# Mamba block and point-wise SDF network on 8 cores: the statistics of x1 move to ScalarE, two products of GpSimd change places, and one sum of TensorE moves behind another

## What was changed

VectorE's `bn_stats` of x1 goes for all tiles but the last. ScalarE's copy of x1 out of PSUM also sums it; two small copies make the mean and its negative, and a Square with that bias sums the squared deviations, into the places that `bn_aggr` reads; the counts are written once at the start. The last tile keeps `bn_stats`, now read from PSUM. GpSimd makes the B product for unit 5 ahead of the C product of unit 2, where it stood behind it. TensorE adds unit 5 after the sum of the softplus parts of a later tile, at the head of the next tile's list, where it stood right behind unit 4.

```diff
--- before.py
+++ after.py
@@ -114,7 +114,8 @@
 
         xr = [sb(f"xr{i}", [P, L])[:, :] for i in range(XR)]
         stats = sb("stats", [P, NT, 6])
-        stats1 = sb("stats1", [P, NT, 6])
+        stats1 = sb("stats1", [P, 3 * (NT - 1) + 6])
+        total, shift = sb("total", [P, 2]), sb("shift", [P, 2])
         mv, mv1 = sb("mv", [P, 2]), sb("mv1", [P, 2])
         dev, dev1 = sb("dev", [P, 1]), sb("dev1", [P, 1])
         vd, vd1 = sb("vd", [P, 1]), sb("vd1", [P, 1])
@@ -226,6 +227,7 @@
         s_ch, s_open, s_sk, s_sum = sem("s_Ch"), sem("s_sums_opened"), sem("s_skip_added"), sem("s_summed")
         s_lastch = sem("s_last_Ch")
         s_yg, s_o, s_res = sem("s_gated"), sem("s_projected"), sem("s_residual")
+        s_total, s_shift = sem("s_x1_summed"), sem("s_x1_mean")
 
         s_f1, s_f1l = sem("s_f1"), sem("s_f1_leaky")
         s_f2, s_f2l = sem("s_f2"), sem("s_f2_leaky")
@@ -622,6 +624,8 @@
             def layer0(i):
                 if i > 0 and real(i + 1):
                     sum_softplus(i + 1)
+                if real(i - 1):
+                    add_states(i - 1, 5)
                 if i == 0:
 
                     pe.wait_ge(s_dve1, 5)
@@ -666,7 +670,6 @@
                     replicate_b(i + 1, 0)
                 if real(i):
                     add_states(i, 4)
-                    add_states(i, 5)
 
             def first_layer(f, pair):
                 for j in (2 * pair, 2 * pair + 1):
@@ -769,7 +772,7 @@
             first_tiles()
             for i in range(NT):
                 layer0(i)
-            for m in (UNITS - 2, UNITS - 1):
+            for m in (UNITS - 3, UNITS - 2, UNITS - 1):
                 add_states(NT - 1, m)
             project_out(NT - 1)
             between()
@@ -878,6 +881,24 @@
             def keep_x1(n):
                 act.wait_ge(s_o, n + 1)
                 A(xr[ring(n)[0]], wk[:, 0, :], ACT.Copy).then_inc(s_res, 1)
+
+            def keep_and_sum_x1(n):
+                act.wait_ge(s_o, n + 1)
+                since(act, s_shift, 2 * (n - 1))
+                A(xr[ring(n)[0]], wk[:, 0, :], ACT.Copy, accum_out=total[:, n % 2:n % 2 + 1]).then_inc(s_res, 1)
+
+            def stats_of_x1(n):
+
+                act.wait_ge(s_res, n + 1)
+                since(act, s_st1, n - 1)
+                A(stats1[:, 3 * n + 1:3 * n + 2], total[:, n % 2:n % 2 + 1], ACT.Copy, scale=1.0 / L).then_inc(s_shift, 1)
+                A(shift[:, n % 2:n % 2 + 1], total[:, n % 2:n % 2 + 1], ACT.Copy, scale=-1.0 / L).then_inc(s_shift, 1)
+                act.wait_ge(s_shift, 2 * n + 2)
+                since(act, s_st1, n)
+
+                act.wait_ge(s_xn, min(n + 4, NT))
+                A(ln, xr[ring(n)[0]], ACT.Square, bias=shift[:, n % 2:n % 2 + 1],
+                  accum_out=stats1[:, 3 * n + 2:3 * n + 3]).then_inc(s_st1, 1)
 
             def decay(n, p):
                 half, g = unit(2 * p)
@@ -953,7 +974,8 @@
                         carry_taps(i + 2)
                         rstd(i + 2)
                     if p == 1 and real(i - 1):
-                        keep_x1(i - 1)
+                        keep_and_sum_x1(i - 1)
+                        stats_of_x1(i - 1)
 
             def first_layer(f, pair):
                 act.wait_ge(s_f1, 2 * (f - 1) + pair + 1)
@@ -967,6 +989,8 @@
                 A(f2[f % 2], first_ps(f, 0), ACT.Prelu, bias=bs2[:, :], alpha=SLOPE).then_inc(s_f2l, 1)
 
             def between():
+
+                act.wait_ge(s_st1, NT)
                 keep_x1(NT - 1)
                 act.wait_ge(s_gv1, 1)
                 A(lnv1[:, :], f_ps[:, 1:2], ACT.Ln, bias=epsc[:, :]).then_inc(s_lnv1, 1)
@@ -1062,9 +1086,11 @@
 
             def layer0(i):
                 for p in range(PAIRS):
+                    if real(i) and p == 1:
+                        times_odd_b(i, p + 1)
                     if real(i):
                         times_c(i, 2 * p)
-                    if real(i) and p < PAIRS - 1 and (i, p) != (0, 0):
+                    if real(i) and p < PAIRS - 1 and p != 1 and (i, p) != (0, 0):
                         times_odd_b(i, p + 1)
                     if real(i + 1) and p == PAIRS - 1:
                         times_odd_b(i + 1, 0)
@@ -1097,6 +1123,7 @@
                 dve.wait_ge(s_wp, W_POOL)
                 V.memset(zeros[:, :], 0.0)
                 V.memset(onec[:, :], 1.0)
+                V.memset(stats1[:, 0:3 * (NT - 1)], float(L))
                 V.memset(epsc[:, :], EPS).then_inc(s_dve0, 1)
                 win = w_x.rearrange("p (o n) -> p o n", o=1).to_broadcast([P, TAPS, 2 * P])
                 V.tensor_tensor(w_conv[:, :, :, :].rearrange("p k h n -> p k (h n)"), tapw, win, ALU.mult).then_inc(s_dve0, 1)
@@ -1237,9 +1264,9 @@
                 since(dve, s_o, n)
                 V.tensor_tensor(yo[:, half, :], y_ps, sz[n % ZR][:, half, :], ALU.mult).then_inc(s_yg, 1)
 
-            def stats_of_x1(n):
-                dve.wait_ge(s_res, n + 1)
-                V.bn_stats(stats1[:, n, :], xr[ring(n)[0]]).then_inc(s_st1, 1)
+            def stats_of_last_x1():
+                dve.wait_ge(s_o, NT)
+                V.bn_stats(stats1[:, 3 * (NT - 1):], wk[:, 0, :]).then_inc(s_st1, 1)
 
             def layer0(i):
                 if i == 0:
@@ -1265,8 +1292,6 @@
                 if real(i):
                     times_b(i, 2)
                     scan(i, 2)
-                if real(i - 1):
-                    stats_of_x1(i - 1)
                 if real(i):
                     scan_odd(i, 2)
 
@@ -1288,9 +1313,10 @@
             def between():
                 last_times_c()
                 gate(NT - 1, 1)
-                stats_of_x1(NT - 1)
+                dve.wait_ge(s_st1, NT - 1)
+                stats_of_last_x1()
                 dve.wait_ge(s_st1, NT)
-                V.bn_aggr(mv1[:, :], stats1[:, :, :]).then_inc(s_mv1, 1)
+                V.bn_aggr(mv1[:, :], stats1[:, :]).then_inc(s_mv1, 1)
                 dve.wait_ge(s_gm1, 1)
                 dve.wait_ge(s_mv1, 1)
                 V.tensor_copy(gm1[:, :], f_ps[:, 0:1]).then_inc(s_dev1, 1)
```

## What the kernel has to compute

```python
# x: (4, 128, 128, 128) = batch, channel, height, width, float32
x = x + layer0(group_norm(x))      # group_norm: 32 groups of 4 channels, over the whole image
x = x + layer1(group_norm(x))

def layer0(v):                     # 16384 steps along the image, 128 channels
    xn = layer_norm(v) * ln_w + ln_b
    xin, z = split(xn @ W_in.T)                        # 2 x 256
    u = silu(causal_conv(xin, 4 taps) + conv_b)
    dt, Bm, Cm = split(u @ W_xproj.T)                  # 8, 16, 16
    delta = softplus(dt @ W_dt.T + b_dt)
    h_t = exp(delta_t * A) * h_(t-1) + (delta_t * u_t) * B_t   # 256 x 16 states
    y_t = sum over the 16 states of h_t * C_t, + u_t * D
    return (y * silu(z)) @ W_out.T

def layer1(v):                     # 1x1 convolutions 128-64-32-16 with leaky ReLU, then for each of
    ...                            # 128 depths an MLP 17-32-32-16-1 with leaky ReLU and a sigmoid
```

## The kernel as it stood

| what | value |
|---|---|
| median of 3 runs | 2202.05 us (2196.97 to 2243.86) |
| the profiled execution: its time, its span | 2187.75 us, 2185.9 us |
| spans of the 8 cores | 2180.2 to 2185.9 us |
| busy: VectorE, TensorE, GpSimd, ScalarE | 1954.0, 1714.8, 1613.6, 1566.1 us |

### Profiler output for the unedited kernel

How to read it: one execution, slowest core, us unless ns; L and a number is a source line. 1 busy time by engine, 2 the same in 40 slices (tenths; PEclk the granted TensorE clock), 3 DMA queues, 4 the chain that set the end, 5 groups by cost and what they waited for, 6 DMA issues and landing times. The chain is left out here.

```text
span 2185.9 us, 29965 instructions; the slowest of 8 cores (2180.2 to 2185.9 us)
## 1 busy us (share of the span) xinstructions
PE 1714.8 (78%) x10650; PEld 511.5 (23%) x10650; DVE 1954.0 (89%) x1652; ACT 1566.1 (72%) x2315; POOL 1613.6 (74%) x434
## 2 busy tenths in 40 slices
PE   4677777777877787777777877777774699999997
PEld 1222222222222222222222222222221112221121
DVE  4599999999999999999999999999999677777773
ACT  1666677777777677677777767766764299999997
POOL 3399999999999999999999999999999200000000
PEclk9788888888889889898898888888886799999998
DMA  6656555566656566655566655656553311000001
GB/s 205 166 143 148 141 141 136 138 153 152 154 143 160 139 153 152 145 141 141 136 153 151 152 143 143 157 142 146 146 149 92 102 26 31 12 12 12 11 12 16
DMA packets 146724, 261.98 MB, mean 120 GB/s; under 512 B 21776, under 2 KB 22256, under 8 KB 146576
## 3 DMA queue, kind: packets, MB, share of 16 engines
q1 hardware_dynamic: 142208, 253.84, 47.4%
q0 software_dynamic: 3504, 5.89, 1.7%
q10 hardware_dynamic: 864, 0.34, 0.1%
HBM read 211.75 MB, written 48.23 MB: 119 GB/s over the span
## 5 line engine op out<-in xcount | busy, mean ns | idle before, releaser
L1047 POOL TENSOR_TENSOR arena<-arena 128x2048 f32<-128x2048 f32 x255 | 1060.8, 4177 | 41.3 <-DVE arena L1221 40.5
L903 ACT ACTIVATE ps<-arena,a_neg 128x512 f32<-128x512 f32 x512 | 346.4, 689 | 381.6 <-DVE arena L1221 381.5
L1230 DVE TENSOR_TENSOR_SCAN arena<-ps,carried,arena 128x512 f32<-128x512 f32 x512 | 612.2, 1254 | 0.0
L1221 DVE TENSOR_TENSOR_SCAN arena<-arena,carried,ps 128x512 f32<-128x512 f32 x508 | 606.8, 1253 | 0.0
L1061 POOL TENSOR_TENSOR arena<-arena 128x2048 f32<-128x2048 f32 x128 | 533.9, 4171 | 42.2 <-DMA arena<-du_d 42.2
L1320 DVE SCALAR_TENSOR_TENSOR arena<-arena,neg_p 128x2048 f32<-128x2048 f32 x128 | 299.1, 2350 | 95.2 <-PE ps L727 95.2
L582 PE MATMUL ps<-arena,sel 128*32 128x512 f32 x2048 | 278.5, 644 | 111.1 <-POOL arena L1047 55.5
L1076 POOL DMA_DIRECT2D out<-arena x16 | 13.9, 868 | 456.3 <-ACT arena L999 456.3
L892 ACT ACTIVATE arena<-arena,a_neg 128x512 f32<-128x512 f32 x512 | 326.4, 709 | 4.7 <-DMA arena<-delta_d 4.3
L1201 DVE TENSOR_TENSOR ps<-ps,arena 128x1024 f32<-128x1024 f32 x254 | 296.3, 1209 | 7.3 <-PE ps L566 7.3
L988 ACT ACTIVATE arena<-ps,b2t 128x1024 f32<-128x1024 f32 x256 | 273.2, 1130 | 23.3 <-PE ps L727 22.8
(11 more groups left out here) (152 smaller groups left out, 1553.6 us busy)
## 6 DMA issues: line engine op xcount, KB each, us to landing
arena<-du_d SPq DMA_DIRECT2D x252, 256.0 KB, 4.8
arena<-delta_d SPq DMA_DIRECT2D x252, 256.0 KB, 5.9
arena<-c_d SPq DMA_DIRECT2D x256, 128.0 KB, 4.5
arena<-b_d SPq DMA_DIRECT2D x256, 64.0 KB, 2.7
delta_d<-arena SPq DMA_DIRECT2D x32, 512.0 KB, 3.6
du_d<-arena SPq DMA_DIRECT2D x32, 512.0 KB, 4.4
arena<-in_x SPq DMA_DIRECT2D x16, 512.0 KB, 16.1
xr<-in_x SPq DMA_DIRECT2D x32, 256.0 KB, 2.6
```

Source lines behind the costliest of these rows:

```text
L903: A(four[:, e, :], drep[:, 4 * half + e, :], ACT.Exp, scale=a_neg[:, 4 * half + e, g:g + 1]).then_inc(s_dAo, 1)
L1047: nc.gpsimd.tensor_tensor(hc[at % CR], H[at % HR], c, ALU.mult).then_inc(s_ch, 1)
L1221: V.tensor_tensor_scan(H[2 * at % HR][:, e, :], dA[at % DR][:, e, :], four[:, e, :], carried[:, m, e:e + 1], ALU.mult, ALU.add).then_inc(s ...
L1230: V.tensor_tensor_scan(H[(2 * at + 1) % HR][:, e, :], four[:, e, :], dBu[at % BR][:, e, :], carried[:, m, e:e + 1], ALU.mult, ALU.add).the ...
```

## Timing with the edit

Run time stayed within half a per cent, up by 0.3%.

The changed kernel took 2204.77 us (median of 18 runs, 2202.51 to 2286.66), the kernel before 2197.76 us beside it (18 runs). The ratio is 1.003, with a 95% interval of 1.0020 to 1.0039: slower by some 7 us, where 2183 us was forecast. The medians are of all runs; those runs in which one half of the chip ran at a lower clock are left out of the ratios.

A forecast was written before the change was run, and what follows sets the result against it. The prediction took layer 0 to be bound by VectorE, with GpSimd close behind. From 2202.05 us it took 18.3 us for the statistics and 0.7 us for the last tile, giving 2183 us, between 2174 and 2200.

The forecast's parts named there:

- the 18.3 us: Layer 0, VectorE: without the statistics 0.59 us a tile leaves the binding list, 18.3 us over 31 tiles, if GpSimd can follow.
- VectorE waits for nothing but the copied delta: Layer 0, in a tile of some 50.9 us: VectorE's only wait is for the copied delta, 0.59 us.
- GpSimd would hold the tile in the old order: Layer 0: 50.0 us of products plus a 1.3 us wait fill GpSimd's tile; the swap was to remove the wait.
- ScalarE's added work is off the path: ScalarE before unit 5's decays: about 1.5 us of added work falls where it stood idle for 3.67 us.
- TensorE waited for ScalarE anyway: Ahead of the softplus sum TensorE waited 2.16 us, so moving unit 5's sum should leave VectorE's 0.59 us delta wait unchanged.
- the last tile's statistics from PSUM save a hop: Last tile: reading the statistics from PSUM saves a hop, under 1 us, entered as 0.7 us.
- The sum started from 2202.05 us: The forecast's whole arithmetic: 2202.05 us less 18.3 and 0.7 us gives 2183 us.
- The path named for a slower result: Next tile's start: normed tile 1.5 us late to VectorE, tile 0.9 us longer, kernel about 2230 us; no separate chance given.

## Afterwards

### Why the prediction was wrong

**The main cause.** The change was forecast at 2183 us and took 2204.77 us, 0.3% more than the kernel before. The 0.59 us that the statistics took from each tile of VectorE were not on the path that ends a tile. While VectorE ran the statistics and the four scans behind them, another chain ran beside: ScalarE's last decay, a table load (1.28 us) and a Silu, then TensorE's z and the replication of B for the last pair. It ended 5.1 us after the scans of unit 4, and VectorE, with the statistics still on it, came for B 5.29 us after them. Without the statistics VectorE is there after 4.7 us and waits. With the statistics moved alone, the waits for B grew from 7.3 to 23.8 us, and the kernel took 2200.29 us, ratio 0.9981 (0.9941 to 1.002): nothing. Once ScalarE's Silu and TensorE's replication of B were each put one place earlier, the same move of the statistics raised the waits for B only from 1.2 to 6.3 us and brought a gain (2183.2 us, ratio 0.9932, without it; 2173.9 us, ratio 0.9842, with it, on another chip; in the traces layer 0 became 7.8 us shorter). So it was the chain to B that kept the gain away. Not all of the 18.3 us came: VectorE then waited 7.6 us for the rstd of the normed tile, the next in line, besides the 6.3 us for B. The two places earlier were worth 0.7% by themselves, only in part by way of the waits for B: the wait for delta fell as well, from 10.9 to 3.4 us, with the granted clock of TensorE ahead of it at 0.85 in place of 0.77.

**What made it slower and not equal.** TensorE's sum of unit 5 was moved out of the gap ahead of the softplus sum. Alone, that move made layer 0 11 to 17 us longer in the traces (the time, ratio 1.0083, 1.003 to 1.0136, also holds some 14 us that four cores lost in layer 1, which the move does not touch). The idle time ahead of the softplus sum went from 51.6 to 88.5 us, its matmuls from 811 to 911 ns, and the granted clock from the sum to the copy of delta from 0.77 to 0.67; ScalarE's copy of delta reached VectorE later (waits of 17.0 in place of 10.9 us), and the waits for B grew as well (13.8 in place of 7.3 us). Both moves of order together, without the statistics, gave 1.0036 (1.0025 to 1.0047), as much as the whole change. The swap of GpSimd's products alone gave no difference, 0.9984 (0.9946 to 1.0022).

**Point by point.**

- That VectorE waits for nothing but the copied delta held for the tile that was read and nearly so for the rest: the view of waits had 7.3 us for B in 5 waits. The step that failed is the one after it, "0.59 us a tile leaves the binding list, over 31 tiles 18.3 us". A view of waits shows which chain came last; it doesn't show how close the next one is. The distance stood in the timeline: B ended at 936.52 us, VectorE took it at 936.68 us. The term of 18.3 us was worth nothing that could be measured.
- That GpSimd would hold the tile in the old order was wrong. Its 1.3 us of waiting in a tile were read as a cost beside its 50.0 us of products; they were its room. With the statistics moved and the old order kept it still waited 45 us for scans, and VectorE never waited for it. That the statistics alone bring next to nothing came true, but not for this reason. The swap of its two products bought nothing: alone 0.9984 (0.9946 to 1.0022).
- That ScalarE's added work is off the path held. The copy, the two small copies, the Square and the reads of the accumulator ran from 936.92 to 938.76 us in one tile, 1.8 us, of which the copy was there before (0.58 us); so 1.3 us were added, where 1.5 were forecast. ScalarE then still waited 2.40 us for VectorE's scan. ScalarE's busy time rose by 36.5 us.

```profile
936.92 0.57 ACT L888 ACTIVATE xr<-ps 128x512 f32<-128x512 f32 x1
937.39 0.19 ACT L888 ACTIVATION_READ_ACCUMULATOR xr<-ps 128x1 f32 x1
...
937.94 0.72 ACT L900 ACTIVATE arena<-xr,shift 128x512 f32<-128x512 f32 x1
938.57 0.19 ACT L900 ACTIVATION_READ_ACCUMULATOR arena<-xr,shift 128x1 f32 x1
...
941.16 0.69 ACT L924 ACTIVATE ps<-arena,a_neg 128x512 f32<-128x512 f32 x1 [2.40 <-DVE arena L1248]
```

- That TensorE waited for ScalarE anyway, so that the wait for delta should stay, was wrong. The matmuls of unit 5 ended in time either way, but TensorE stood idle longer without them and the sum then ran slower. That was treated as free because the wait was not TensorE's own limit.
- That the last tile's statistics from PSUM save a hop held: from the last gate to the aggregation of the statistics it was 4.98 us before and 4.43 us after, 0.55 us where 0.7 were put.
- The sum started from 2202.05 us, the median of three runs; beside the changed kernel the one before took 2197.76 us. Those 4.3 us made the forecast higher, so they hide a part of the miss.
- The path named for a slower result (unit 5's sum ahead of the replicated B and the centring, so that the normed tile comes late) was not it; no wait of note for the normed tile appears in the changed kernel. A slower result came from the same moved instruction, by way of the softplus sum.

### What to carry to other kernels

Before an instruction is taken off the busiest engine, look up when the next thing that engine needs was ready, in the same timeline: the gain of the removal ends there (here 0.16 us of 0.59). Shorten the chain that runs beside it first, or together with it; here two swaps of neighbours were worth 0.7%, and the removal, worth nothing before them, became worth some 8 us of layer 0. Idle time of an engine that waits for the busiest one, as GpSimd's 1.3 us a tile, can be room and not a cost. And work that fills a gap of TensorE ahead of a sum that others wait for is better left there: with it taken out, the granted clock of the sum went from 0.77 to 0.67.

### What the runs showed of the hardware

- The clock of TensorE decides short chains. In the changed kernel z and the replicated B took 1.10 and 1.02 us in a tile where the granted clock was 1.00 (2.4 GHz), and 1.53 and 1.91 us in the next at 0.58 (partly 1.2 GHz); VectorE's wait behind them was 0.39 and 1.68 us. Ahead of the slower one TensorE had stood idle 1.60 us, ahead of the faster 1.55 us, so the last gap alone doesn't tell them apart. The Trainium skill, page "TensorE: Matmul & The Clock Gate", section "HAM oscillation — how this bites in real kernels", tells of a loop in which TensorE's pause in every round brings the clock down again in every round. The traces agree in part, for the softplus sum: in one tile of the kernel before, behind a gap of 2.16 us, the granted clock was 0.69 over 949.5 to 955.0 us, and with the mean gap at 3.0 us in place of 1.7 the matmuls of the sum were 12% longer (911 in place of 811 ns). Not every tile was at the lower level, as the chain behind the scans shows with 1.00 in one tile and 0.58 in the next.
- A load of ScalarE's tables took 1.28 us in the trace, and the Silu started 1.29 us after the load did (945.61 to 946.90 us). The Trainium skill, page "ScalarE: Activation LUTs", section "What ACT_TABLE_LOAD costs", gives 1283 ns for the load and 1380 ns for a drain beside it. The load agrees; no time for a drain shows here, and the measurement stands.
- With sums of a row asked for (`accum_out`), ScalarE runs an instruction of its own behind the activation to read the accumulator, 0.19 us, of which about 0.1 us showed beyond the activation's own end.
- Layer 1 ran at a granted clock of 0.81 on two cores of one execution and of 0.93 on four cores of each of two others, with 42 and 14 us added, although no edit touched it. What brings it down is open. The slowest core sets the metric, so medians of those kernels carry it; a stretch of the trace compared by itself does not.
